# A four-layer post-norm kernel: identity products on TensorE ahead of the first input, per-tile residuals, waits and steps reordered

**Trace summary.** One profiled execution on the slowest core, in us unless ns is written; L12 is line 12 of the kernel. 1 busy time (PEld: TensorE's weight loads), 2 busy tenths in 40 slices (PEclk: granted clock), 3 DMA queues, 4 the chain that ended last, 5 costly groups with the idle time before them and its releaser, 6 DMA issues.

```text
span 119.7 us, 2130 instructions
## 1 busy us (share of the span) xinstructions
PE 97.2 (81%) x604; PEld 77.6 (65%) x604; DVE 89.9 (75%) x285; ACT 72.5 (61%) x283; POOL 62.0 (52%) x97
## 2 busy tenths in 40 slices
PE   0669799999999998998688738597999998867850
PEld 0549588998887896976666514354776786656740
DVE  0662697687879779588998697989799999977410
ACT  4021748656873465553448586753856976698882
POOL 6143006423533234143474259574988887878861
PEclk9999999999999999999999999869999999999996
DMA  2999200000000000000000000000000000022005
GB/s 71 317 296 367 85 0 0 5 5 0 0 0 0 5 0 3 0 0 3 5 0 0 0 0 0 3 0 0 0 0 5 0 0 0 0 90 82 11 3 175
DMA packets 3676, 4.59 MB, mean 38 GB/s; under 512 B 320, under 2 KB 2896, under 8 KB 3664
## 3 DMA queue, kind: packets, MB, share of 16 engines
q1 hardware_dynamic: 3376, 4.19, 10.7%
q10 hardware_dynamic: 288, 0.26, 0.7%
HBM read 3.40 MB, written 1.05 MB: 37 GB/s over the span
## 4 chain that ended last, share of the span: by engine, by line
PE 63%; DVE 15%; ACT 10%; issue 5%; DMA 3%; POOL 2%; POOLq 1%; DVEq 0%; ACTq 0%
PE psum L605 10%; PE psum L586 9%; PE psum L581 7%; PE psum L446 5%; PE psum L596 4%; PE psum L477 3%; PE psum L499 3%; DMA x<-in_x 3%; PE psum L512 3%; PE psum L458 2%; PE psum L453 2%; PE psum L505 2%; PE psum L491 2%; DVE y L1218 2%; DVE psum L1248 2%
## 5 line engine op out<-in xcount | busy, mean ns | idle before, releaser
L586 PE MATMUL psum<-wguT,xqT 128*128 128x352 f32 x32 | 13.1, 493 | 3.7 <-DVE hs_inv L1063 3.7
L605 PE MATMUL psum<-wdC,hT 128*128 128x128 f32 (+1 forms) x96 | 13.0, 282 | 1.6 <-ACT hT L754 1.5
L605 PEld LDWEIGHTS psum<-wdC,hT 128*128 128x128 f32 (+1 forms) x96 | 11.6, 191 | 3.6 <-ACT hT L754 3.2
L329 POOL TENSOR_TENSOR h_n<-h,hs_inv 128x704 f32<-128x704 f32 (+1 forms) x9 | 11.3, 1253 | 5.2 <-DVE hs_inv L1063 5.0
L581 PE MATMUL psum<-wguT,xqT 128*128 128x352 f32 x32 | 13.3, 499 | 0.7 <-ACT xqT L754 0.7
L336 POOL TENSOR_TENSOR h_q<-h_c,hs_tie 128x704 f32<-128x704 f32 (+1 forms) x9 | 11.2, 1254 | 1.6 <-DVE h_c L1257 1.2
L586 PEld LDWEIGHTS psum<-wguT,xqT 128*128 128x128 f32 x32 | 6.2, 203 | 8.5 <-DVE hs_inv L1063 4.8
L865 ACT ACTIVATE sil<-psum,rs 128x352 f32<-128x352 f32 x16 | 8.7, 553 | 4.3 <-PE psum L586 4.2
L446 PE MATMUL psum<-x 128*128 128x128 f32 x32 | 6.2, 367 | 4.1 <-DMA x<-in_x 4.1
L1239 DVE TENSOR_TENSOR h<-sil,psum 128x352 f32<-128x352 f32 x16 | 7.9, 511 | 1.6 <-ACT sil L865 1.6
L881 ACT ACTIVATE hT<-psum 128x256 f32<-128x256 f32 x16 | 6.1, 380 | 4.5 <-PE psum L596 4.5
(11 more groups left out here) (170 smaller groups left out, 275.3 us busy)
## 6 DMA issues: line engine op xcount, KB each, us to landing
x<-in_x SPq DMA_DIRECT2D x4, 256.0 KB, 4.8
x0T<-in_xT SPq DMA_DIRECT2D x4, 256.0 KB, 6.8
out<-x SPq DMA_DIRECT2D x3, 256.0 KB, 2.1
wgu<-in_w_gate_up SPq DMA_DIRECT2D x1, 384.0 KB, 4.5
wag<-in_w_agent SPq DMA_DIRECT2D x1, 256.5 KB, 6.0
out<-x SPq DMA_DIRECT2D x2, 128.0 KB, 1.7
wffn<-in_w_ffn SPq DMA_DIRECT2D x1, 182.0 KB, 5.8
wdn<-in_w_down SPq DMA_DIRECT2D x1, 176.0 KB, 3.5
```

Source lines behind the costliest of these rows:

```text
L329: pool.tensor_tensor(tiles(h_n[:, u % 2, half(u)]), tiles(h[:, u % 2, half(u)]), each_of_tiles(hs_inv[:, u % 2, half(u)], width(u)), ALU.m ...
L586: pe.matmul(U_(j)[:, 0:INNER], xqT[:, t, :], wguT[:, 1, :], start=True, stop=True).then_inc(s["gu_ps"], 1)
L605: m = pe.matmul(T_(t)[:, 3 * P:4 * P], hT[0:CH[c], u % 2, j, c, :], wdC[0:CH[c], c, :], start=(c == 0), stop=(c == 2))
```

**Starting point.**

| What | Value |
|---|---|
| median of 3 runs (lowest to highest) | 122.04 us (121.62 to 122.18) |
| the profiled execution: own time / span | 121.46 us / 119.7 us |
| PE / DVE / ACT / POOL busy | 81% / 75% / 61% / 52% |
| chain that ended last: PE / DVE / ACT / issue / DMA | 63% / 15% / 10% / 5% / 3% |
| identity matrix written by GpSimd | by 1.46 us |
| first product on TensorE, released by the load of the first x | 4.12 us |
| loads: steady traffic ends | near 13 us |

**Reference program.**

```python
# x: 8 batches x 256 tokens x 128
x = layernorm(x + attention(x))          # 16 heads of 8 columns, softmax over features, Wo
x = layernorm(x + experts(x))            # base + shared + 2 of 6 routed experts, rank 16
x = layernorm(x + agent_attention(x))    # softmaxes over features and over tokens
h = silu(fp4(x) @ fp4(w_gate).T) * (fp4(x) @ fp4(w_up).T)   # inner width 352
x = layernorm(x + fp4(h) @ fp4(w_down).T)
# fp4(v): blocks of 16, scale = max|v| / 6, round to {0, .5, 1, 1.5, 2, 3, 4, 6} with sign, times scale
```

**Change tried.** TensorE gets 13 products of the identity with itself, in groups of 7, 3, 2 and 1: the 7 stand ahead of `grams(0)`, the others around the first two groups' attention steps. GpSimd sets one small constant before it writes the identity, not after. In steps with several waits their order is swapped. `result` goes from units of two tiles to single tiles, and `inner_transposes(t)` then waits for the residual of tile `t-2` alone, not of that tile's unit. ScalarE gets one small Silu ahead of `silu(6)`. The order of loads changes (`load_ffn` and `load_x(3)` earlier, `load_down` later), and so do the lists of TensorE, ScalarE, VectorE and GpSimd throughout; no step but these is added or taken out.

```diff
             load_x(0)
             load_shared()
-            load_down()
+            load_ffn()
             load_gate_up()
             load_x(1)
             load_x(2)
+            load_down()
+            load_x(3)
             load_xT(0)
-            load_ffn()
             load_agent()
             ...
-            load_x(3)
...
-            def keep_warm(where, n):
+            def keep_warm(n):
                 pe.wait_ge(s["ident"], 1)
                 for _ in range(n):
-                    pe.matmul(where[:, 0:P], ident[:, :], ident[:, :], start=True, stop=True)
+                    pe.matmul(bank[7][:, 0:D], ident[:, :], ident[:, :], start=True, stop=True)
...
             def inner_transposes(t):
...
-                    pe.wait_ge(s["y4"], unit_of(t - TB) + 1)
+                    pe.wait_ge(s["y4"], t - TB + 1)
...
+            keep_warm(7)
             grams(0)
+            base_prep()
             gram_q(0)
+            keep_warm(3)
             head_scores(0)
             grams(1)
             grams(2)
             gram_q(1)
+            keep_warm(2)
+            keep_warm(1)
             head_scores(1)
             attn_values(0)
+            gram_q(2)
             attn_map(0)
+            attn_out(0)
             agent_prep()
...
             inner_transposes(8)
+            down(8)
             inner_transposes(9)
-            down(8)
+            inner_transposes(10)
             down(9)
-            inner_transposes(10)
+            down(10)
             inner_transposes(11)
-            down(10)
             down(11)
             inner_transposes(12)
             inner_transposes(13)
             down(12)
+            inner_transposes(14)
             down(13)
-            inner_transposes(14)
             inner_transposes(15)
...
-            def result(u):
-                dve.wait_ge(s["y4_ps"], tiles_in(u)[-1] + 1)
-                for t in tiles_in(u):
-                    m = dve.tensor_tensor(y4[:, t, :], y3[:, t, :], T_(t)[:, 3 * P:4 * P], ALU.add)
-                m.then_inc(s["y4"], 1)
+            def result(t):
+                dve.wait_ge(s["y4_ps"], t + 1)
+                dve.tensor_tensor(y4[:, t, :], y3[:, t, :], T_(t)[:, 3 * P:4 * P], ALU.add).then_inc(s["y4"], 1)
```

More of the change, by code:

```diff
@@ L294, in root1 @@
             def root1(g):
+                pool.wait_ge(s["ss1"], g + 1)
                 pool.wait_ge(s["consts"], 3)
-                pool.wait_ge(s["ss1"], g + 1)
                 link(pool.tensor_scalar(var1[:, gt(g)], ss[:, 3, gt(g)], LN_EPS, 0.0, ALU.add, ALU.add))
@@ L344, in root4 @@
                 pool.tensor_tensor(rs[:, 2, t], var[:, 2, t], minus_half[:, 0:width(u)], ALU.pow).then_inc(s["rs4"], 1)
+            constants()
             identity()
-            constants()
             centring()
@@ L350, in _ @@
             head_mask()
-            down_norm()
             gate_up_norm()
@@ L354, in _ @@
             root1(0)
+            root1(1)
             deviation(0)
-            root1(1)
             deviation(1)
@@ L360, in _ @@
             root2(1)
+            down_norm()
             deviation(2)
@@ L365, in _ @@
             root2(3)
-            down_value()
+            root3(0)
             input_norm(0)
             input_value(0)
-            root3(0)
             input_norm(1)
@@ L372, in _ @@
             input_norm(2)
+            down_value()
+            input_value(2)
             root3(1)
-            input_value(2)
+            root3(2)
             inner_norm(0)
@@ L377, in _ @@
             inner_norm(1)
+            input_value(3)
+            root3(3)
+            inner_norm(2)
             inner_value(0)
[L379 to L382, removed]
             inner_norm(3)
@@ L386, in _ @@
             inner_norm(4)
+            inner_value(3)
             root4(0)
-            inner_value(3)
+            root4(1)
             inner_norm(5)
-            root4(1)
             inner_value(4)
@@ L394, in _ @@
             inner_value(5)
+            inner_norm(7)
+            root4(3)
             inner_value(6)
-            root4(3)
-            inner_norm(7)
             inner_norm(8)
+            inner_value(7)
             root4(4)
-            inner_value(7)
             inner_value(8)
@@ L449, in gram_q @@
             def gram_q(g):
+                pe.wait_ge(s["gram_sb"], g + 1)
                 pe.wait_ge(s["ld_qk"], 16)
-                pe.wait_ge(s["gram_sb"], g + 1)
                 for i, b in enumerate(batches_of(g)):
@@ L466, in attn_map @@
             def attn_map(g):
+                pe.wait_ge(s["av_sb"], g + 1)
                 pe.wait_ge(s["wo_c"], 1)
-                pe.wait_ge(s["av_sb"], g + 1)
                 for i, b in enumerate(batches_of(g)):
@@ L473, in attn_out @@
             def attn_out(g):
+                pe.wait_ge(s["mix"], g + 1)
                 pe.wait_ge(s[f"ld_xT{g}"], 16)
-                pe.wait_ge(s["mix"], g + 1)
                 for i, b in enumerate(batches_of(g)):
@@ L480, in experts_in @@
             def experts_in(g):
+                pe.wait_ge(s["y1_sb"], g + 1)
                 pe.wait_ge(s["ld_ffn"], 16)
-                pe.wait_ge(s["y1_sb"], g + 1)
                 for i, t in enumerate(tiles_of(g)):
@@ L494, in ffn_base @@
             def ffn_base(g):
+                pe.wait_ge(s["ss1"], g + 1)
                 pe.wait_ge(s["weff"], 1)
                 pe.wait_ge(s["y1_sb"], g + 1)
-                pe.wait_ge(s["ss1"], g + 1)
                 for i, t in enumerate(tiles_of(g)):
@@ L501, in routed_transposes @@
             def routed_transposes(g):
+                pe.wait_ge(s["hw"], g + 1)
                 pe.wait_ge(s["std"], g + 1)
-                pe.wait_ge(s["hw"], g + 1)
                 for i, t in enumerate(tiles_of(g)):
@@ L508, in ffn_out @@
             def ffn_out(g):
+                pe.wait_ge(s["hwT_sb"], g + 1)
                 pe.wait_ge(s["wrb_c"], 1)
-                pe.wait_ge(s["hwT_sb"], g + 1)
                 for i, t in enumerate(tiles_of(g)):
@@ L561, in values @@
             def values(g):
+                pe.wait_ge(s["ux"], g + 1)
                 pe.wait_ge(s["wv2_c"], 1)
-                pe.wait_ge(s["ux"], g + 1)
                 for i, b in enumerate(batches_of(g)):
@@ L575, in gate_up @@
                 u, j = unit_of(t), t % TB
+                if t >= TB:
+                    pe.wait_ge(s["sil"], t - TB + 1)
+                pe.wait_ge(s["xqT_sb"], max(t // QT, j) + 1)
                 if t == 0:
                     pe.wait_ge(s["wgu_sb"], 2)
-                pe.wait_ge(s["xqT_sb"], max(t // QT, j) + 1)
-                if t >= TB:
-                    pe.wait_ge(s["sil"], t - TB + 1)
                 pe.matmul(G_(j)[:, 0:INNER], xqT[:, t, :], wguT[:, 0, :], start=True, stop=True)
+                if u > EARLY:
+                    pe.wait_ge(s["h"], t - TB + 1)
                 if u and j == 0:
                     pe.wait_ge(s["hinv"], min(u, EARLY))
-                if u > EARLY:
-                    pe.wait_ge(s["h"], t - TB + 1)
                 pe.matmul(U_(j)[:, 0:INNER], xqT[:, t, :], wguT[:, 1, :], start=True, stop=True).then_inc(s["gu_ps"], 1)
@@ L613, in _ @@
             gram_q(1)
+            keep_warm(2)
+            keep_warm(1)
             head_scores(1)
             attn_values(0)
+            gram_q(2)
             attn_map(0)
+            attn_out(0)
             agent_prep()
-            gram_q(2)
-            attn_out(0)
             attn_values(1)
-            base_prep()
             rows1(0)
+            attn_map(1)
             head_scores(2)
-            attn_map(1)
             experts_in(0)
@@ L627, in _ @@
             gate_up_prep()
+            experts_in(1)
+            rows1(1)
+            grams(3)
+            attn_values(2)
             ffn_base(0)
-            rows1(1)
-            attn_values(2)
-            grams(3)
             attn_map(2)
-            experts_in(1)
             gram_q(3)
@@ L638, in _ @@
             rows1(2)
+            head_scores(3)
+            experts_in(2)
+            routed_transposes(1)
             ffn_base(1)
-            head_scores(3)
-            routed_transposes(1)
-            experts_in(2)
             ffn_out(1)
+            token_grams(0)
             attn_values(3)
-            token_grams(0)
+            key_row(0)
             attn_map(3)
-            key_row(0)
             attn_out(3)
             token_grams(1)
+            rows1(3)
             key_column(0)
-            rows1(3)
+            ffn_base(2)
+            key_row(1)
             value_query(0)
             experts_in(3)
-            key_row(1)
+            routed_transposes(2)
             score_rows(0)
-            routed_transposes(2)
-            ffn_base(2)
+            ffn_base(3)
+            ffn_out(2)
             key_column(1)
-            ffn_out(2)
             score_columns(0)
             value_query(1)
-            ffn_base(3)
+            token_sums(0)
+            routed_transposes(3)
```

(193 more changed lines are left out.)

3 lines of the change are left out of this document (removed).

**Outcome.** Faster: a run takes 4.4% less time than it did.

The changed kernel took 117.91 us (median of 4 runs, 116.0 to 118.6) against 122.11 us before; the ratio is 0.956 with a 95% interval of 0.946 to 0.966. Runs more than 1.5% above the fastest of the same kernel are left out of the ratios, here two of the four after (the medians above give 0.966), and some kernels here spread by up to 5 us from run to run. The profiled execution took 117.25 us, with a span of 115.5 us, 4.2 us less than before.

The account below looks back on a forecast made before the run. Three stretches were taken to decide, with TensorE or a loop through it carrying the waits: the slow start, the end loop, the low clock at 75 to 84 us. 122.0 - 2 - 1.5 = 118.5 us; predicted 118.4 us, range 115.2 to 121.2.

Parts of the forecast that it names:

- its own two terms: The savings subtracted from 122.0 us: 2 us net at the start and 1.5 us at the end.
- The identity products raise the clock early: Start: seven products run before x comes, so TensorE's first steps run faster; net 2 us, most expected to carry through.
- The parts of the sum: Start, steps at the later pace: 1.2 + 0.75 + 1.1, about 3 us, less about 1 us for delaying `grams(0)`.
- the 1.2 us counted for them: Start: `grams(0)` takes 2.09 us where the same eight instructions take 0.89 us later; 1.2 us to save.
- The last stage per tile: End, from 106 us: residuals per tile and transposes between two `down` close some TensorE idle time; 1.5 us.
- the 0.6 us forecast: End loop: idle time closed per pair of tiles, about 0.6 us, over two to three pairs.
- The period it read: End loop from residual to residual: 109.14 - 105.91 = 3.2 us for two tiles, TensorE working about 2.4 us.
- The fall of the clock near 75 us: 75 to 84 us, granted clock 0.81 after TensorE idle time; the new order moves it either way, counted as nothing.
- the forecast's 2 us: 75 to 84 us: the low clock was said to cost about 2 us.
- The forecast's way to slower: Longer waits between 54 and 80 us keep the clock low 4 us longer, eating both gains: 122.8 us; slower 0.08.
- The early Silu is nearly free: ScalarE: the early Silu is one small extra instruction, nearly free; no term in the sum.

**Why the prediction was right.**

The prediction gave 118.4 us (115.2 to 121.2) and the kernel took 117.91 us. The gain has three causes, of which by the traces the first is the largest: the identity products let the first attention steps run at TensorE's full clock (1.74 us), the order of the waits shortens the hand-overs between engines (about 1.2 us), and the last stage by single tiles lets TensorE stand still less (1.17 us). Each was measured by putting it alone into the kernel before. They add up to 4.1 us of the 4.2 us by which the profiled span and the last `down` product came earlier. That the sum fits so closely is in part chance, as the paragraph below the list shows, and so is the forecast's: it left out the order of the waits, and its own two terms were 0.6 us too large together. In measured times the order is another: with the waits alone reordered the kernel before fell by 2.4 us (122.16 to 119.78), with the products alone by 1.8 us, with the last stage alone by 0.9 us. The waits come out larger there mostly because TensorE's clock, which falls near 77 us in the kernel before, did not fall in that kernel (1.4 us); in the changed kernel it still does, near 68 us.

- *The identity products raise the clock early, net 2 us, and most of it carries through.* Right, and nearly all carries through. With the products alone, one trace against one, the third group of `grams` ended 1.74 us earlier (10.79 against 12.53 us) and the last product of the kernel also 1.74 us earlier; the time fell from 121.59 to 119.76 us. The parts of the sum were off both ways, and that the total held is luck: the first grams themselves still ran mostly at the low clock (1.72 us with the products alone, 2.09 us before, not the 0.89 us of the later pace), so of the 1.2 us counted for them 0.4 us came. The first head scores, which the forecast did not count, fell from 1.22 to 0.50 us.
- *The last stage per tile, 1.5 us.* Right in mechanism, the term was 0.3 us too large. Put alone into the kernel before, the new last stage shortened the distance from the first transposes of the inner values to the last `down` product from 30.11 to 28.94 us. The forecast took it from TensorE's idle time in the loop; for four tiles TensorE stood still for 1.9 of 6.86 us before and for 0.6 of 5.53 us after, which is 0.67 us a pair, close to the 0.6 us forecast. The period it read was wrong, though: 109.14 - 105.91 runs from the second residual of one pair to the first of the next, and the period was 3.4 us, not 3.2 us.
- *The fall of the clock near 75 us: counted as nothing.* Fair on balance. In the kernel after it fell too, at about 68 to 71 us, and its price, read from the kernel before with and without a fall, was 1.4 us rather than the forecast's 2 us. But it is the largest uncertainty: in the kernel before with only the waits reordered it did not fall at all, and the stretch between the third and the fourth input transposes took 7.63 us instead of 8.99 us. The forecast's way to slower (the low clock lasts 4 us longer, 122.8 us) does not follow from its own price: some 3.4 us of low clock were put at about 2 us, so 4 us more cost a little over 2 us and lead to about 121 us; the longer waits that were to cause it had no figure.
- *The early Silu is nearly free.* Right, and it hides nothing. It runs at 79.58 us for 0.19 us, long after the activation table for Silu was loaded by the first `silu` at 59.69 us for 1.28 us. The Trainium skill gives about 1283 ns for such a load ("ScalarE: Activation LUTs", What ACT_TABLE_LOAD costs); the trace agrees with its 1.28 us. To hide that load, the step would have to stand ahead of the first `silu`, and there is little room: the last Exp step ends at 59.67 us, 0.02 us before the load. No run tried it.
- *Missing from the forecast:* the order of the waits. It had no term in the sum. Alone in the kernel before, with the wait that ends last written first, it saved 0.85 us between the third group of `grams` and the last `token_grams` and 0.35 us in the last stage. At three hand-overs that were followed, TensorE started 0.05 to 0.06 us after its input was done, instead of 0.15 us.

For the new lists of the middle and the order of the loads the three parts leave 0.1 us of 4.2 us, but that is a balance of two larger differences. At 53 us, the end of the last `token_grams`, the kernel after is 0.3 us behind the sum of products and waits (a lead of 2.25 us against 1.74 + 0.85 us). From there to the first `inner_transposes` it takes 31.30 us against 31.79 us, 0.5 us less than before, which none of the three parts explains. The middle's lists were not tried alone, and the clock's fall lies in their stretch, so how much they give or take there stays open.

**What to carry to other kernels.**

While TensorE waits for its first input, products of a constant that is ready early buy the full clock for the real steps soon after; in this kernel, where before the change TensorE was busy 46 of the 50 us up to 54 us, the lead was kept to the end. Where a step waits for several semaphores, write first the one that ends last; it saved about 0.09 us at each hand-over that was followed here. Where a buffer is handed on in a loop, let its release be as fine as its use, but change the lists of all engines together: with TensorE's old list and wait in the last stage among the others' new lists, the kernel took 120.15 us at the least, against 116.0 us.

**What the runs showed of the hardware that was not expected.**

Whether TensorE's clock falls in a half-idle stretch cannot be read from the stretch. The kernel before and the one with reordered waits both have two idle gaps of TensorE of 1.8 to 1.9 us, 4.9 us apart, ahead of 77 us. These are the steps that end the gaps, before and then with the waits reordered:

```profile
71.16 0.86 PE L586 MATMUL psum<-wguT,xqT 128*128 128x352 f32 x2 [1.85 <-DVE hs_inv L1063]
76.08 1.00 PE L586 MATMUL psum<-wguT,xqT 128*128 128x352 f32 x2 [1.86 <-DVE hs_inv L1063]
...
70.55 0.86 PE L586 MATMUL psum<-wguT,xqT 128*128 128x352 f32 x2 [1.79 <-DVE hs_inv L1063]
75.42 0.86 PE L586 MATMUL psum<-wguT,xqT 128*128 128x352 f32 x2 [1.80 <-DVE hs_inv L1063]
```

In the first the clock then fell to 0.5 for some 3 us, in the second it stayed at 1.00. In the changed kernel it fell near 68 us, and in the same kernel without the identity products, 2.6 us later in all its steps, it stayed at 1.00. The Trainium skill says that "the default state is throttled, and activity releases the throttle" ("TensorE: Matmul & The Clock Gate", What's actually happening). The start agrees, 0.26 us for an instruction of TensorE's first grams and 0.11 us for one of the later grams; what decides a fall between two near-equal patterns no run here shows. Its price here is about 1.4 us. How much of a run is at the low clock does not explain every spread: the four runs of the changed kernel, 116.0 to 118.6 us, all have the same mean clock of 0.985, and one run of the kernel before, at a mean clock of 1.00, took 121.12 us where another at 0.976 took 121.16 us. What makes those runs differ stays open. In the kernel with TensorE's part of the last stage undone, time and clock do go together: 120.15 us at 0.997, 124.76 us at 0.927.
